# Absolute values of the quantised groups in PSUM, another opening and gated loads, in a new order

## The edit

The absolute values of v move from an SBUF buffer into PSUM, with a bank for each group. In the opening, tile by tile, the first group's transposed input goes through two banks and two copies, its products run ahead of their bias products, and the three dummy products between them are gone. On the load queues, the second group's input moves from ScalarE's queue to SyncE's, that of the third and fourth group waits until the first tile has landed, `w_ffn` waits until `w_fp4` has landed, and Wo moves behind `w_fp4`. The order of the calls on all four engines and nearly all banks are new. No instruction of the arithmetic is added or dropped but for the first group's copy, which becomes two.

```diff
-WARM_UP = 24
+WARM_UP = 23
-UT_BANK = (0, 5, 0, 4)
+UT_BANK = (6, 2, 1)
+FIRST_UT_BANK = (0, 1)
...
+VA_BANK = (6, 7, 4, 2)
...
-        v_y, v_abs, vT = (per_group(n, D) for n in ("v_y", "v_abs", "vT"))
+        v_y, vT = (per_group(n, D) for n in ("v_y", "vT"))
...
+        first_uT_psum = [bank[b][:, 0:P] for b in FIRST_UT_BANK]
+        v_abs = [tiles(b) for b in VA_BANK]
...
@@ SyncE, the loads @@
-            for g in range(2, GROUPS):
-                load(x_in[g], group_of(x, g), x_loaded[g])
+            load(x_in[1], group_of(x, 1), x_loaded[1])
+            sp.wait_ge(first_x_loaded[0], 16)
+            load(x_in[2], group_of(x, 2), x_loaded[2])
+            load(x_in[3], group_of(x, 3), x_loaded[3])
+            load(col[:, :], cols[:, :], cols_loaded)
             load(w_rows[:, :], w_fp4[:, :], w_fp4_loaded)
-            load(col[:, :], cols[:, :], cols_loaded)
+            load(wo_turned, w_attn[:, 3 * D:4 * D], wo_loaded)
+            sp.wait_ge(w_fp4_loaded, 16)
             load(w_ff[:, :], w_ffn[:, :], w_ffn_loaded)
@@ GpSimd, the middle and the end of its order @@
             root6(0)
+            root6(1)
             h_scale_up(2)
+            h_scale_up(3)
             h_scale_down(5)
-            h_scale_up(3)
             h_scale_up(4)
             h_scale_down(6)
             h_scale_down(7)
             h_scale_up(5)
             h_scale_up(6)
-            root6(1)
             root6(2)
@@ ScalarE @@
-            act.dma_start(out=x_in[1], in_=group_of(x, 1)).then_inc(x_loaded[1], 16)
-            act.dma_start(out=wo_turned, in_=w_attn[:, 3 * D:4 * D]).then_inc(wo_loaded, 16)
...
+            def first_copy(t):
+                act.wait_ge(first_turned, t + 1)
+                copy(uT[0][:, t, :], first_uT_psum[t]).then_inc(first_uT_ready, 1)
...
-            copy_uT(0)
+            first_copy(0)
+            first_copy(1)
             exp_k(0)
@@ TensorE @@
+            def tile_product(psum, t, rhs):
+                return nc.tensor.matmul(psum[:, t, :], uT[0][:, t, :], rhs, start=t == 0, stop=False)
...
+            def first_keys(t):
+                if t == 0:
+                    pe.wait_ge(w_attn_loaded, 16)
+                pe.wait_ge(first_uT_ready, t + 1)
+                tile_product(k_psum[0], t, wk)
...
+            def keys_bias(g):
+                biases_ready()
+                token_bias(k_psum[0], BIAS_K, False).then_inc(keys_done, 1)
...
             first_turn(0)
             first_turn(1)
-            stay_busy(1, 3)
-            keys(0)
-            values(0)
+            first_values(0)
+            first_values(1)
+            first_keys(0)
+            first_keys(1)
+            values_bias(0)
+            keys_bias(0)
+            first_queries(0)
             start_r(0)
-            queries(0)
+            queries_bias(0)
             turn_u(1)
             keys_values(0)
-            centre_wo()
+            set_row_col()
+            keys(1)
             turn_u(2)
...
-            stay_busy(5, 7)
+            pe.wait_ge(silu_ready, 6)
+            stay_busy(7, 12)
             down(1)
@@ VectorE, the opening @@
             first_statistics(0)
+            first_statistics(1)
             first_aggregate(0)
-            first_statistics(1)
+            split_bias(0)
             first_add_eps(0)
+            split_bias(1)
             first_aggregate(1)
-            split_bias(0)
+            split_bias(2)
             first_add_eps(1)
-            split_bias(1)
-            split_bias(2)
+            split_bias(3)
             first_normalise(0)
-            split_bias(3)
+            split_bias(4)
             first_normalise(1)
-            split_bias(4)
             split_bias(5)
+            split_bias(6)
             statistics1(1)
-            split_bias(6)
             aggregate1(1)
@@ VectorE, the end @@
             residual2(0)
             h_add_rounder(7)
+            residual2(1)
             h_minus_grid(7)
             last_scale_up(0)
             last_scale_up(1)
             last_scale_up(2)
-            residual2(1)
             residual2(2)
```

More of the change, by code:

```diff
@@ L34 @@
 EPS_FEATURE = (P * EPS_LN) ** 0.5
-WARM_UP = 24
-UT_BANK = (0, 5, 0, 4)
[L40 to L61, removed]
+WARM_UP = 23
+UT_BANK = (6, 2, 1)
+FIRST_UT_BANK = (0, 1)
+V_BANK = (2, 3, 2, 7)
+K_BANK = (3, 1, 7, 6)
+Q_BANK = (4, 6, 0, 4)
+KV_BANK = (7, 2)
+ATT_BANK = (4, 1, 7, 7)
+OT_BANK = (3, 3, 1, 5)
+R_BANK = (5, 4, 0, 2)
+N2T_BANK = (6, 4, 4, 4)
+S_BANK = (3, 0, 7, 5)
+T_BANK = (3, 5, 1, 7)
+VAR_BANK = (7, 1, 3, 3)
+W_BANK = (2, 3, 1)
+VA_BANK = (6, 7, 4, 2)
+VT_BANK = (0, 6, 7, 5)
+GATE_BANK = (7, 1, 5, 6, 2, 7, 2, 3)
+UP_BANK = (2, 0, 3, 4, 1, 6, 5, 4)
+HT_BANK = (5, 5, 2, 3, 2, 2, 5)
+LAST_HT_BANK = (7, 2, 4)
+D_BANK = (0, 7, 1, 3, 6, 0, 5, 1)
+HID_BANK = ((2, 6, 5, 5), (6, 7, 6, 1), (4, 5, 3, 1), (6, 3, 4, 6))
+ROW_COL_BANK = 0
+WO_BANK = 3
+W2_BANK = 1
 def bfloat16_parts(value):
@@ L428, in h_scale_up @@
                                    ALU.mult).then_inc(hq_ready, 1)
-            build_centring()
             first_root(0)
             first_root(1)
-            centre_x(0)
+            build_centring()
             pads()
             root1(1)
+            build_head_mask()
             root1(2)
+            root1(3)
+            centre_x(0)
             centre_x(1)
-            build_head_mask()
-            scale_centring()
-            root1(3)
+            centre_x(2)
+            root(0, 2)
             w_scale_down(0)
             w_scale_down(1)
-            root(0, 2)
+            scale_centring()
+            root(1, 2)
             w_scale_up_(0)
+            root(2, 2)
             w_scale_down(2)
             w_scale_up_(1)
-            root(1, 2)
-            centre_x(2)
+            root(0, 3)
+            root(0, 4)
             w_scale_up_(2)
-            root(2, 2)
-            root(0, 3)
+            root(0, 5)
             root(3, 2)
-            root(0, 4)
-            root(0, 5)
             root(1, 3)
+            root(2, 3)
+            root(1, 4)
+            root(2, 4)
+            root(1, 5)
+            root(2, 5)
             centre_x(3)
[L457 to L460, removed]
             h_scale_down(0)
-            root(2, 5)
             root(3, 3)
-            h_scale_up(0)
             h_scale_down(1)
             root(3, 4)
-            h_scale_down(2)
+            h_scale_up(0)
             root(3, 5)
             h_scale_up(1)
+            h_scale_down(2)
             h_scale_down(3)
@@ L662, in _ @@
             copy_v(1)
-            exp_q(0)
             exp_q(1)
+            copy_row_col()
+            copy_uT(3)
+            copy_wo()
             exp_q(2)
-            abs_w(0)
+            exp_k(2)
             copy_v(2)
-            copy_uT(3)
-            abs_w(1)
-            exp_k(2)
+            exp_k(3)
             copy_oT(0)
+            exp_q(3)
+            square2(0)
             copy_v(3)
-            exp_k(3)
-            square2(0)
             normalise2(0)
-            exp_q(3)
             copy_oT(1)
             affine2(0)
-            abs_w(2)
[L680 to L690, removed]
-            copy_oT(3)
[L692 to L699, removed]
+            abs_w(0)
+            square2(1)
+            copy_w2()
+            relu(0, 2)
+            abs_w(1)
+            normalise2(1)
+            relu(0, 0)
+            copy_oT(2)
+            relu(0, 1)
+            relu(0, 3)
+            square2(2)
+            affine2(1)
+            square3(0)
+            normalise2(2)
+            copy_s(0)
+            abs_w(2)
+            copy_oT(3)
             relu(1, 2)
             affine2(2)
-            normalise2(3)
+            square4(0)
+            relu(1, 3)
+            relu(1, 1)
+            relu(1, 0)
+            square2(3)
             square5(0)
-            copy_s(1)
-            square3(1)
+            relu(2, 3)
             relu(2, 0)
@@ L708, in _ @@
             relu(2, 2)
+            normalise2(3)
+            square3(1)
+            copy_s(1)
+            abs_v(0)
+            square3(2)
             affine2(3)
-            relu(2, 3)
-            abs_v(0)
+            copy_s(2)
             copy_w(0)
             square4(1)
-            square3(2)
-            copy_s(2)
             copy_vT(0)
+            square4(2)
             copy_w(1)
+            relu(3, 0)
+            silu_gate(0)
             square5(1)
-            silu_gate(0)
+            square5(2)
+            silu_gate(1)
+            add_mean(0)
+            relu(3, 1)
             relu(3, 2)
[L721 to L724, removed]
+            relu(3, 3)
             abs_v(1)
-            square5(2)
-            relu(3, 3)
-            abs_h(0)
             square3(3)
             copy_s(3)
+            abs_h(0)
+            abs_v(2)
             copy_vT(1)
-            abs_v(2)
+            square4(3)
             silu_gate(2)
-            square4(3)
+            abs_h(1)
+            copy_vT(2)
+            copy_w(2)
```

(278 more changed lines are left out.)

75 lines of the change are left out of this document (38 added, 37 removed).

## The computation

```python
def linear_attention(x):                      # 16 heads of 8
    Q, K = elu(x @ Wq + bq) + 1, elu(x @ Wk + bk) + 1
    V = x @ Wv + bv
    KV, Ksum = einsum("nshd,nshm->nhmd", K, V), K.sum(axis=1)
    Z = 1 / (einsum("nlhd,nhd->nlh", Q, Ksum) + 1e-6)
    return einsum("nlhd,nhmd,nlh->nlhm", Q, KV, Z).reshape(...) @ Wo + bo

def attn(x):
    x = layer_norm(x + linear_attention(x), g1, beta1)
    return layer_norm(x + relu(x @ W1 + b1) @ W2 + b2, g2, beta2)

def fp4(x):                                   # blocks of 16 along the last axis
    scale = maximum(max(abs(block)) / 6, 1e-12)
    return GRID[searchsorted(MID, abs(x / scale))] * sign(x) * scale

def ffn(x):                                   # 128 -> 352 -> 128
    h = silu(fp4(x) @ fp4(w_gate).T) * (fp4(x) @ fp4(w_up).T)
    return fp4(h) @ fp4(w_down).T

x = x + layernorm(attn(layernorm(x)))
x = x + layernorm(ffn(layernorm(x)))
```

## Baseline

| | before |
|---|---|
| time, median of 2 runs | 78.19 us (78.09 to 78.29) |
| the profiled execution | 77.72 us, its span 76.0 us |
| spans of the 8 cores | 75.3 to 76.0 us |
| busy: TensorE, VectorE, ScalarE, GpSimd | 67.0, 55.2, 53.3, 45.5 us |
| chain that ended last | TensorE 44%, VectorE 31%, ScalarE 6%, DMA 5%, issue 5%, GpSimd 5% |

### Profiler output for the unedited kernel

The page is one execution under the profiler, slowest core; times in us unless marked ns, Lnnn a source line. Parts: engine busy times, 40 slices in busy tenths (PEclk is TensorE's granted clock), DMA queues, the critical chain, the costliest instruction groups (busy, mean ns, idle before and its releaser), DMA issues.

```text
span 76.0 us, 1494 instructions; the slowest of 8 cores (75.3 to 76.0 us)
## 1 busy us (share of the span) xinstructions
PE 67.0 (88%) x426; PEld 54.7 (72%) x426; DVE 55.2 (73%) x197; ACT 53.3 (70%) x177; POOL 45.5 (60%) x95
## 2 busy tenths in 40 slices
PE   3985899899999999999999999499999689998920
PEld 2752898799999898988989685288577355596910
DVE  3359799898758800215596489999999999999750
ACT  0572448748579569988989996749983569877720
POOL 6669798800651983371494634359357095979950
PEclk9999999999999999999999999999999999999999
DMA  0949940000000000000000000000000000001142
GB/s 6 199 100 245 287 166 4 0 9 0 0 0 0 0 0 4 9 0 0 0 0 0 0 0 0 0 0 0 0 0 9 0 4 0 4 0 35 52 121 69
DMA packets 2624, 2.51 MB, mean 33 GB/s; under 512 B 428, under 2 KB 2360, under 8 KB 2616
## 3 DMA queue, kind: packets, MB, share of 16 engines
q1 hardware_dynamic: 2160, 2.15, 10.1%
q10 hardware_dynamic: 456, 0.27, 1.6%
HBM read 1.89 MB, written 0.52 MB: 32 GB/s over the span
## 4 chain that ended last, share of the span: by engine, by line
PE 44%; DVE 31%; ACT 6%; DMA 5%; issue 5%; POOL 5%; POOLq 1%; ACTq 1%; DVEq 0%
PE bank L905 7%; PE bank L918 7%; PE bank L793 7%; DMA bias_f<-in_bias_rows 5%; PE bank L779 5%; DVE silu L1387 4%; DVE bank L1391 4%; PE bank L868 3%; DVE silu L1405 3%; PE bank L858 2%; DVE h_y L1410 2%; PE bank L850 2%; POOL hq L427 2%; PE bank L983 2%; PE bank L912 2%
## 5 line engine op out<-in xcount | busy, mean ns | idle before, releaser
L386 POOL TENSOR_TENSOR rstd<-var_eps,minus_half 128x2 f32<-128x2 f32 x16 | 11.5, 720 | 16.6 <-ACT junk L507 11.9
L422 POOL TENSOR_TENSOR h_y<-silu,h_inv 128x352 f32<-128x352 f32 x8 | 6.5, 812 | 4.8 <-DVE h_inv L1401 4.7
L918 PE MATMUL bank<-hidT,w_centred 128*128 128x256 f32 x32 | 8.3, 386 | 0.5 <-ACT hidT L568 0.5
L905 PE MATMUL bank<-x1T,w_ff 128*128 128x256 f32 x32 | 8.5, 382 | 0.0
L1008 PE MATMUL bank<-ones 128*128 128x256 bf16 x44 | 7.3, 315 | 1.3 <-DVE ones L1428 1.2
L568 ACT ACTIVATE hidT<-bank,col 128x256 f32<-128x256 f32 x16 | 7.1, 474 | 0.0
L918 PEld LDWEIGHTS bank<-hidT,w_centred 128*128 128x128 f32 x32 | 5.7, 190 | 1.9 <-ACT hidT L568 1.3
L983 PE MATMUL bank<-wdT,hT 128*128 128x129 f32 (+1 forms) x48 | 6.5, 280 | 0.5 <-ACT hT L503 0.5
L1008 PEld LDWEIGHTS bank<-ones 128*128 128x128 bf16 x44 | 4.9, 115 | 2.6 <-DVE ones L1428 1.2
L983 PEld LDWEIGHTS bank<-wdT,hT 128*128 128x128 f32 (+1 forms) x48 | 5.9, 190 | 1.1 <-ACT hT L503 0.8
L905 PEld LDWEIGHTS bank<-x1T,w_ff 128*128 128x128 f32 x32 | 5.8, 190 | 1.0
(11 more groups left out here) (161 smaller groups left out, 190.7 us busy)
## 6 DMA issues: line engine op xcount, KB each, us to landing
w_rows<-in_w_fp SPq DMA_DIRECT2D x1, 560.0 KB, 7.2
w_ff<-in_w_ffn SPq DMA_DIRECT2D x1, 512.0 KB, 7.6
out_y<-y_out SPq DMA_DIRECT2D x8, 64.0 KB, 1.6
x_in<-in_x SPq DMA_DIRECT2D x2, 128.0 KB, 4.9
w_at<-in_w_attn SPq DMA_DIRECT2D x1, 192.0 KB, 4.1
x_in<-in_x ACTq DMA_DIRECT2D x1, 128.0 KB, 4.8
x_in<-in_x ACTq DMA_DIRECT2D x1, 64.0 KB, 2.6
x_in<-in_x SPq DMA_DIRECT2D x1, 64.0 KB, 2.4
```

Source lines behind the costliest of these rows:

```text
L386: pool.tensor_tensor(of_group(rstd[n], g), of_group(var_eps[n], g), minus_half[:, :], ALU.pow).then_inc(rstd_ready[n], 1)
L422: pool.tensor_tensor(blocks(h_y[k]), blocks(h[k]), spread(h_inv[k], HB), ALU.mult).then_inc(h_y_ready, 1)
L905: nc.tensor.matmul(hid_psum[g][c], w_ff[:, c * P:(c + 1) * P], x1T[g], start=True, stop=True).then_inc(hid_done[c], 1)
L918: last = nc.tensor.matmul(s_psum[g], w2[:, c * D:(c + 1) * D], hidT[g][c][:, :, :], start=False, stop=c == HC - 1)
```

## Timing with the edit

Change in run time: +1.6%.

| | before | changed |
|---|---|---|
| time, median | 78.10 us (10 runs) | 79.34 us (11 runs) |
| ratio | | 1.0162, 95% interval 1.0118 to 1.0207 |
| profiled execution, its span | 77.72, 76.0 us | 80.44, 78.7 us |
| spans of the 8 cores, profiled | 75.3 to 76.0 us | 75.6 to 78.7 us |
| busy: TensorE, VectorE, ScalarE, GpSimd | 67.0, 55.2, 53.3, 45.5 us | 69.0, 54.9, 53.1, 44.5 us |

The account below looks back on a forecast made before the run. TensorE was taken to bound the kernel after the opening, VectorE later. From 78.19 us, 0.9 us for the opening (1.37 us at most, less a third) and 0.1 us for PSUM gave about 77.2 us, range 76.0 to 78.5.

Parts of the forecast that it names:

- a shorter opening: Opening before TensorE's dense stage: at most 1.37 us saved, about 0.9 us of it expected to reach the end.
- The new order puts the statistics behind it: 0.47 us: VectorE's opening: second group's statistics move behind the last bias part, which they held up; counted as a 0.47 us gain.
- Both stages hold the same work after the change, so what counts is when the first one starts: TensorE's dense stage, then VectorE's: work unchanged, so the first stage's start counts, and whether the new order leaves gaps.
- The 0.90 us for products that run ahead of the bias: TensorE's opening: first group's keys and values, 0.45 us each, run before the bias is there, replacing dummies; 0.90 us gained.
- the two gains, counted at 1.37 us: Opening: 0.47 us from the statistics' move plus 0.90 us from first group's early keys and values, at most 1.37 us.
- The PSUM term: VectorE's eight steps with the absolute values of v in PSUM: nearly nothing per column, counted as 0.1 us gained.
- The loads give nothing: Load queues: the gated loads come well before their use, so they were given no gain.
- the feared stall of GpSimd by the earlier last root: VectorE-bound stage: GpSimd waits for second tile's last product, starving VectorE; some 2 us lost, 79.9 us; over 2% slower: 0.09.

## Looking back

### Why the prediction was wrong

The forecast was 77.2 us, between 76.0 and 78.5, from a shorter opening. Measured were 79.34 us against 78.10, a ratio of 1.0162 (1.0118 to 1.0207).

**The main cause is the opening, of which the prediction had the sign wrong.** With VectorE's opening calls alone put back as they were, the changed kernel took 78.40 us, 0.9995 of the kernel before (0.9963 to 1.0027): the loss was gone. The new order splits the bias first. Its rows land late on some cores (first used at up to 5.9 us, against 3.3 to 3.6 us on others), and now both of the first group's inverse roots and the second group's statistics wait behind them. In the changed kernel the first gated product of the feed-forward layer (VectorE's product with the silu of the gate) started 40.45 to 40.49 us after the bias rows' first use on seven of eight cores. Before, it was 38.9 to 39.2 us on the cores where the rows were late, and with VectorE's opening put back 39.51 us. So VectorE's calls in the opening cost 0.98 us on such a core, of the 1.55 us (40.48 against 38.93) by which its first gated product came later; the rest is 0.79 us behind the opening, less 0.22 us that the rest of the new opening gains. As the slowest core is the metric, the latest landing of eight counts.

**The step that failed: "The new order puts the statistics behind it: 0.47 us", counted as a gain.** The prediction took the second group's statistics for something that holds up the bias, and counted their move behind it as a gain, because the first group's products stood next on the chain. But TensorE's dense stage can only go on once the second group has been normalised and turned, and the statistics are the head of that path. They started at 7.99 us in place of 6.99, and the second group had been turned 5.94 us after the bias rows' first use in place of 5.18.

**A second step failed: "Both stages hold the same work after the change, so what counts is when the first one starts".** The work was the same and TensorE had no gap in this stage, but the new order reaches the feed-forward layer later in it. From the end of the second group's transposition to ScalarE's load of the silu table it took 32.74 us in place of 31.96, and from there to the first gated product 1.8 us in both. The 0.79 us of these two stretches are half of the 1.55 us by which the first gated product came later, and they stayed when VectorE's opening was put back (34.55 us to the first gated product, against 34.54 us changed and 33.75 us before). In the changed kernel ScalarE copies `wuT` and computes a part of the hidden layer right ahead of the table load, where before it had copied `wuT` earlier. That this order is the reason was not tried.

**The 0.90 us for products that run ahead of the bias were real, and in the changed kernel worth nothing.** TensorE did them early, and then stood idle 0.76 us before the second group's transposition; between 9 and 12 us it was busy 2.25 of 3.00 us, where it had been busy 3.00. Only with VectorE's opening put back was the second group turned sooner than before, 4.96 us after the bias rows' first use against 5.18: the two gains, counted at 1.37 us, came to 0.22 us there.

**A collision was not foreseen.** The new order has GpSimd build the centring matrix behind the first two roots, just when VectorE casts the second bias part: 0.78 us in place of 0.30. With this one call of GpSimd put back ahead of the roots the cast took 0.22 us and the kernel 78.70 us, a ratio of 1.0044 (0.9981 to 1.0107). Which of GpSimd's instructions held the cast stays open. It fits that VectorE's new opening, put alone into the kernel before, where the cast took 0.33 us, cost so little: 1.0015 (0.9985 to 1.0045), 0.46 us on the cores with late rows as against 0.98 us in the changed kernel.

**The PSUM term had the right sign, and in the new order the placement is worth about ten times as much.** It was put at 0.1 us, from mean durations by column. With the absolute values alone moved back to SBUF the changed kernel took 80.55 us, 1.0286 (1.0232 to 1.0341) in place of 1.0162, so PSUM saves 1.2 us by the times, and 0.8 to 1.1 us by the stretches of the cores' traces. The mean was the wrong thing to read. Two of the eight rounding steps met a product of GpSimd on SBUF and took 0.92 and 0.81 us in place of 0.40 and 0.35. The Trainium skill states the rule in "SBUF — State Buffer", section "SBUF: two separate sides": a VectorE operation with two SBUF inputs and a GpSimd operation that reads SBUF exclude one another for the whole instruction. The trace agrees where the step began inside GpSimd's product: the 0.92 us step began at 49.33 us and ended at 50.25, 0.28 us after GpSimd's product (49.97), and with one input in PSUM the same overlap left it at 0.40 us. In the kernel before seven of the eight steps took 0.41 to 0.43 us and one 0.58 us, so there was little to save there, and 0.1 us was near the truth for that order; it is the new order that makes the steps meet GpSimd's products.

**Right were two smaller points.** The loads give nothing: with them queued as before, 1.0131 (1.0090 to 1.0172), which can't be told from the change. And the feared stall of GpSimd by the earlier last root did not come: from the first gated product to the end the changed kernel takes 31.9 us against 32.1 before.

**What stays open.** With the opening put back, 39.5 us still lie between the bias rows and the first gated product against 38.9 before. Less the 0.2 us that the second half saves, that kernel should be 0.4 us slower than the one before, and its time shows at most 0.2 us. And part of the changed kernel's median may be TensorE's clock. In the changed kernel the slowest core had a mean granted clock of 0.971 to 0.978 in 4 of 12 executions. With VectorE's opening put back this happened in none of 10, and with only the first group's variance moved ahead of the bias in 3 of 4. In the changed kernel's profiled execution core 5 shows where (the granted clock is third from the right):

```profile
6.00:9.00 3.00, 1.58 (x9) 1.00 (x8) 2.89 (x14) 0.55 (x2) 2.10 (x10) 1.00 0.82 181
9.00:12.00 3.00, 3.00 (x16) 2.42 (x15) 2.45 (x15) 0.75 (x2) 2.10 (x6) 0.55 0.33 105
```

The clock was full while TensorE was busy 1.58 of 3.00 us, with an idle 1.28 us before the first transposition, and 0.55 on the mean in the 3 us behind that, 0.50 (the lower level of 1.2 GHz) between 10 and 12 us. This core's first gated product came 0.5 us later after the bias rows than on the others. The idle time alone doesn't explain it: with VectorE's new opening in the kernel before, one core idled 1.27 us at the same place, was busy 1.54 of the 3.00 us, and kept its full clock. The executions without it took 79.05 to 79.53 us, so it isn't the main cause. It was not tried by itself.

### What to carry to other kernels

Before moving work off one load's path, ask what each engine's next dense stage really waits for: here it was the second group's normalisation and not the first group's products, and a gain ahead of it ended as idle time. In a program in fixed order, a step that waits for a small load must stand behind everything that doesn't need it, since on some core of eight the load is late. And where VectorE and GpSimd work side by side, read single durations and not means: an operand in PSUM is worth little by the column and much where the two meet.

### What the runs showed of the hardware

- A load of 6 KB of bias rows, issued at 1.24 us, was first used between 3.3 and 5.9 us on the cores of one and the same execution, and which core was last changed from run to run. It is that spread, and not the mean, that the slowest core pays for.
- A cast of 12 x 129 elements took 0.78 us on all eight cores of the changed kernel, 0.30 us on all eight before, and 0.22 to 0.30 us with GpSimd's building of the centring matrix moved ahead of the roots.
- A VectorE step with two inputs in SBUF that began 0.15 us into a product of GpSimd on SBUF took 0.92 us, and 0.40 us in the same overlap with one input in PSUM.
